# Grouped-attention heads on one core: output products between query rounds, another order in compression and in the first slots, and a norm with one power

**Profiler page.** The page is one execution under the profiler, slowest core; times in us unless marked ns, Lnnn a source line. Parts: engine busy times, 40 slices in busy tenths (PEclk is TensorE's granted clock), DMA queues, the critical chain, the costliest instruction groups (busy, mean ns, idle before and its releaser), DMA issues. The chain is left out here.

```text
span 2305.3 us, 50519 instructions
## 1 busy us (share of the span) xinstructions
PE 2070.0 (90%) x21632; PEld 1435.3 (62%) x21632; DVE 1375.6 (60%) x2280; ACT 1110.3 (48%) x2024; POOL 409.3 (18%) x329
## 2 busy tenths in 40 slices
PE   6768758999689999886869999999999999999997
PEld 1122327888433333543658887888888888888886
DVE  6869754454545555356456666666666666666665
ACT  0046022322245555212546666666666666666664
POOL 0000132221000000002322222121221312212211
PEclk9979879999789999878899999999999999999998
DMA  9900032221220000001200010100101000010000
GB/s 389 398 9 0 22 106 64 68 60 40 97 74 0 0 0 0 17 10 45 118 1 1 23 38 23 38 1 23 37 23 38 23 16 23 23 38 1 1 1 10
DMA packets 24694, 109.35 MB, mean 47 GB/s; under 512 B 2724, under 2 KB 11972, under 8 KB 16832
## 3 DMA queue, kind: packets, MB, share of 16 engines
q1 hardware_dynamic: 24520, 106.78, 12.7%
HBM read 89.41 MB, written 0.56 MB: 39 GB/s over the span
## 5 line engine op out<-in xcount | busy, mean ns | idle before, releaser
L2653 PE MATMUL gh_psH<-gh_w,gh_zT 128*128 128x256 f32 x2048 | 479.6, 382 | 0.7 <-DVE g_hacc L2613 0.7
L2653 PEld LDWEIGHTS gh_psH<-gh_w,gh_zT 128*128 128x128 f32 x2048 | 374.1, 190 | 68.3 <-issue 25.1
L2485 POOL TENSOR_TENSOR gh_p<-gh_p,gh_tot 128x800 f32<-128x800 f32 x128 | 192.4, 1525 | 841.4 <-DVE gh_tot L2601 841.4
L2636 PEld LDWEIGHTS gh_psR<-g_xT,gh_qkv 128*128 128x128 f32 x2016 | 238.0, 191 | 22.5 <-issue 21.8
L2636 PE MATMUL gh_psR<-g_xT,gh_qkv 128*128 128x128 f32 x2016 | 250.8, 283 | 1.0 <-DVE gh_v L2592 1.0
L2514 ACT ACTIVATE gh_sq<-gh_zT 128x2048 f32<-128x2048 f32 x64 | 237.3, 3708 | 2.5 <-DVE gh_dred L2556 2.5
L2503 ACT ACTIVATE gh_qT<-gh_psR 128x512 f32<-128x512 f32 x252 | 150.9, 599 | 79.6 <-PE gh_psR L2636 79.6
L2545 ACT ACTIVATE gh_pT<-gh_psR 100x512 f32<-100x512 f32 x256 | 139.3, 595 | 95.1 <-PE gh_psR L2662 95.1
L2537 ACT ACTIVATE gh_zT<-gh_psS 128x512 f32<-128x512 f32 x128 | 75.7, 595 | 213.1 <-PE gh_psS L2727 213.1
L2573 DVE TENSOR_REDUCE gh_top<-gh_psS 128x16 f32<-128x1600 f32 x64 | 116.8, 1824 | 96.8 <-PE gh_psS L2684 96.8
L2599 DVE TENSOR_REDUCE gh_tot<-gh_p 128x16 f32<-128x1600 f32 x64 | 116.5, 1820 | 76.2 <-ACT gh_p L2532 76.2
(11 more groups left out here) (490 smaller groups left out, 3328.5 us busy)
## 6 DMA issues: line engine op xcount, KB each, us to landing
gene_ring<-in_genes SPq DMA_DIRECT2D x39, 1120.0 KB, 11.9
gh_w<-in_g_w SPq DMA_DIRECT2D x8, 2048.0 KB
delta_y_rolled<-delta_y SPq DMA_DIRECT2D x32, 448.0 KB
gh_qkv<-in_g_qkv SPq DMA_DIRECT2D x8, 1224.5 KB, 5.4
lstm_w<-in_lstm SPq DMA_DIRECT2D x1, 4608.0 KB, 14.6
lstm_maskB<-lstm_mask_rows SPq DMA_DIRECT2D x4, 1024.0 KB, 13.3
delta_w<-in_delta SPq DMA_DIRECT2D x1, 1408.0 KB, 7.1
g_pre<-in_g_pre SPq DMA_DIRECT2D x1, 1405.0 KB
```

The source lines that it names most:

```text
L2485: nc.gpsimd.tensor_tensor(PR[:, spans, :, :], PR[:, spans, :, :], tot[:, spans, :].unsqueeze(3).broadcast_to([P, SPANS // 2, 4, LATENT]), ...
L2636: ins = mm(to[:, h * P:(h + 1) * P], G[:, group % 2, lo:lo + GDIM], XT[:, tile * P:(tile + 1) * P], start=True, stop=True)
L2653: ins = mm(psH[:, 0:FF2], zT[:, t.v % 2, h, :, :].rearrange("p r t -> p (r t)"), W1[:, t.out_group % 2, h, :], start=h == 0, stop=h == GHE ...
```

**Timings so far.**

| | before |
|---|---|
| median of 3 runs | 2308.47 us (2307.88 to 2309.16) |
| profiled execution | 2307.12 us, span 2305.3 us, mean granted clock 0.95 |
| PE (TensorE) busy | 2070.0 us, 90% of the span |
| DVE (VectorE) busy | 1375.6 us, 60% |
| ACT (ScalarE) busy | 1110.3 us, 48% |
| POOL (GpSimd) busy | 409.3 us, 18% |
| compression, 1133.8 to 1170.6 us | 36.8 us |
| heads, 1170.9 to about 2248 us | a slot of 16.6 us, 64 units |
| PE busy from 1500 to 1800 us | 298.80 of 300.00 us, granted clock 1.00 |
| PE busy from 1173 to 1210 us | 24.71 of 37.00 us, granted clock 0.87 |

**Task.**

```python
def _l2norm(x, d):
    n = jnp.maximum(jnp.linalg.norm(x, axis=-1, keepdims=True), 1e-12)
    return x / n * d ** 0.5
b, s, d = x.shape                       # x is _layernorm(h): mean taken off, divided by the spread
xn = _l2norm(x, d) * gamma_norm
q = (xn @ Wq_w + Wq_b).reshape(b, s, G, H, DQK)
kv = xn @ Wkv_w + Wkv_b
k, v = (kv[..., :G * DQK], kv[..., G * DQK:])
w = jax.nn.silu(k @ aw1_w + aw1_b) @ aw2_w + aw2_b
w1 = jax.nn.softmax(w, axis=-1) / s
w2 = jax.nn.softmax(w, axis=-2) / L * LSW
w = (w1 + w2) / (1.0 + LSW)
kc = jnp.einsum('bsd,bsl->bld', k, w).reshape(b, L, G, DQK)
vc = jnp.einsum('bsd,bsl->bld', v, w).reshape(b, L, G, DV)
qk = jnp.einsum('bsghd,blgd->bghsl', q, kc) * (1.0 / DQK ** 0.5)
att = jax.nn.softmax(qk, axis=-1)
z = jnp.einsum('bghsl,blgd->bsghd', att, vc).reshape(b, s, G * H * DV)
zn = _l2norm(z, G * H * DV) * wz_g1
h1 = jax.nn.silu(zn @ wz_w1 + wz_b1)
```

**Patch.**

1. The norm of compression takes one power of the product of both variances, in place of two powers and a product of them (`NormBoth`).
2. In compression the two bias products (`aw2_row`) stand before the transposes of the tokens. Two query rounds stand before the transposes of `tk`, and two behind them, ahead of the product for `bqk`. The first unit's scores with the keys (`aps`, `AT`) are computed at the end of compression.
3. In the first two slots the queries of the next unit come right behind the score products, the exponential comes before the copy of the coefficients `BT`, and VectorE takes the sum of the exponentials before the next scores and the values. Slot 0 asks for one set of queries (before: two), slot 1 for two (before: one).
4. The 16 output products are cut into (6, 5, 1, 2, 2): 6 stand between the keys and the values of a new group, 5 before the value product, 1 between the second and the third query round, and 2 and 2 among the transposes as before.

```diff
+class NormBoth:
+
+    def __init__(self, c, name, stack, second_eps, floor, width):
...
+    def statistics(self, o, src):
...
+        floor = self.floor / self.width
+        v.tensor_scalar(self.least[:, :], self.mean_var[:, :, 1], floor, floor * LN_EPS, ALU.mult, ALU.add)
+        o.after(v.tensor_scalar(self.total[:, :], self.mean_var[:, :, 1], 1.0 + self.second_eps,
+                                self.second_eps * LN_EPS, ALU.mult, ALU.add))
+        v.tensor_tensor(self.total[:, :], self.total[:, :], self.least[:, :], ALU.max).then_inc(self.s_total, 1)
+
+    def power(self, pool):
+
+        pool.wait_ge(self.s_total, 1)
+        self.c.nc.gpsimd.tensor_tensor(self.both[:, :], self.total[:, :], self.c.half_neg[:, 0:TILES], ALU.pow
+                                       ).then_inc(self.s_both, 1)
+
+    def apply(self, dve, dst, src, s_tile):
+
+        v = self.c.nc.vector
+        dve.wait_ge(self.s_both, 1)
...
-        norm = NormTwice(c, "gc_n", st, 0.0, NORM_FLOOR ** 2)
+        norm = NormBoth(c, "gc_n", st, 0.0, NORM_FLOOR ** 2, float(P))
...
@@ -2248,11 +2290,11 @@
                 a(QT[:, 4 * r:4 * r + 4, :].rearrange("p h t -> p (h t)"), bank(2 + r), ACT.Copy
                   ).then_inc(s["read"], 1)
 
+            act.wait_ge(s["sub"], 1)
+            a(tk[:, :, :], tk[:, :, :], ACT.Exp).then_inc(s["exp"], 1)
             act.wait_ge(s["kbqps"], 1)
             a(kbq_b[:, :], psM[:, 1, P:2 * P], ACT.Copy).then_inc(s["kbq"], 1)
             a(kbq[:, :], psM[:, 0, P:2 * P], ACT.Copy).then_inc(s["kbq"], 1)
-            act.wait_ge(s["sub"], 1)
-            a(tk[:, :, :], tk[:, :, :], ACT.Exp).then_inc(s["exp"], 1)
             act.wait_ge(s["kzero"], 1)
             first_keys(0)
...
-            v.tensor_tensor(bqk[:, :, :], psM[:, :, :].rearrange("p a (i n) -> p (a i) n", n=P),
-                            kbq_b[:, :].unsqueeze(1).broadcast_to([P, TILES, P]), ALU.add)
+            o.after(v.tensor_tensor(bqk[:, :, :], psM[:, :, :].rearrange("p a (i n) -> p (a i) n", n=P),
+                                    kbq_b[:, :].unsqueeze(1).broadcast_to([P, TILES, P]), ALU.add))
+            dve.wait_ge(s["aps"], 1)
+            v.tensor_tensor(AT[:, :].rearrange("p (h t) -> p h t", t=PLACES),
+                            psT[:, 0:GHEADS * PLACES].rearrange("p (h t) -> p h t", t=PLACES),
+                            bqk[:, 0, 0:GHEADS].unsqueeze(2).broadcast_to([P, GHEADS, PLACES]), ALU.add)
...
@@ -2331,11 +2377,11 @@
                 mm(psM[:, 0, 0:LATENT], w("wk")[:, g * P:(g + 1) * P], aw1, start=g == 0, stop=g == GROUPS8 - 1)
                 ins = mm(psM[0:LATENT, 1, 0:1], aw1, w("bk")[:, g:g + 1], start=g == 0, stop=g == GROUPS8 - 1)
             ins.then_inc(s["mps"], 1)
-            transpose_tokens(c, pe, psT, X, s["x"], s["xps"])
             row_one = w("one", 1).broadcast_to([1, P])
             for half in range(2):
                 mm(psX[:, half, :, 0:LATENT], row_one,
                    w("aw2_row", 1).unsqueeze(1).broadcast_to([1, TILES // 2, LATENT]), start=True, stop=False)
+            transpose_tokens(c, pe, psT, X, s["x"], s["xps"])
...
             for r in range(2):
                 round_(r, projected)
+            for r in range(2, 4):
+                round_(r, queries)
             pe.wait_ge(s["p1"], 1)
             for i in range(TILES):
                 ins = tr(psW[0:LATENT, i * P:(i + 1) * P], tk[:, i, :], c.ident[:, :])
             ins.then_inc(s["p1ps"], 1)
+            for r in range(4, 2 + ROUNDS):
+                round_(r, queries)
             pe.wait_ge(s["kbq"], 2)
             for i in range(TILES):
                 ins = mm(psM[:, i // 4, i % 4 * P:(i % 4 + 1) * P], XT[:, i * P:(i + 1) * P], kbq[:, :],
                          start=True, stop=True)
             ins.then_inc(s["bqkps"], 1)
-            for r in range(2, 2 + ROUNDS):
-                round_(r, queries)
             pe.wait_ge(s["wl"], 1)
             flat = wl[:, :, :].rearrange("p b t -> p (b t)")
             for i in range(TILES):
                 ins = tr(psX[:, i // 4, i % 4, 0:LATENT], flat[:, i * P:(i + 1) * P], c.ident[0:LATENT, 0:LATENT])
             ins.then_inc(s["wlps"], 1)
+            pe.wait_ge(s["read"], 2 + ROUNDS)
+            for par in range(2):
+                for q in range(SPANS):
+                    ins = mm(psT[q * 32:(q + 1) * 32, 0:GHEADS * PLACES],
+                             KT[:, par, :, :, :].rearrange("p n r t -> p (n r t)")[:, q * 32:(q + 1) * 32],
+                             QT[:, :, (2 * q + par) * PLACES:(2 * q + par + 1) * PLACES], start=par == 0, stop=par == 1)
+            ins.then_inc(s["aps"], 1)
...
@@ -2430,20 +2484,21 @@
             def __init__(self, v, base):
                 self.v, self.base = v, base
                 self.opens, self.mids, self.closes = v < UNITS, 1 <= v <= UNITS, v >= 2
-                self.leads, self.asks = v + 1 < UNITS, v + 2 < UNITS
+                self.leads, self.early, self.asks = v + 1 < UNITS, v < 2, 1 <= v < UNITS - 2
                 self.preps = self.asks and (v + 2) % TILES == 0
...
-                self.prep_at = base
-                self.ask_at = base + 2 * self.preps
+                self.prep_at = base + ROUNDS * self.early
+                self.ask_at = self.prep_at + 2 * self.preps
                 self.turn_at = self.ask_at + ROUNDS * self.asks
                 self.end = self.turn_at + SPANS * self.opens
-                self.pieces = (4, 4, 8, 0) if v == UNITS else (GHEADS, 0, 0, 0) if v > UNITS else (0, 12, 2, 2)
-
-        slots, base = [], ROUNDS
+                self.pieces = (4, 4, 0, 0, 8, 0) if v == UNITS else (0, GHEADS, 0, 0, 0, 0) if v > UNITS \
+                    else (0, 6, 5, 1, 2, 2)
+
+        slots, base = [], 0
         for v in range(UNITS + 2):
             slots.append(Slot(v, base))
...
@@ -2524,12 +2583,11 @@
                             ins = a(KT[:, par, q * ROWS // 4:(q + 1) * ROWS // 4, par, :], rows[:, :, par, :],
                                     ACT.Identity, bias=g(nxt, "bk"))
                         ins.then_inc(s["read"], 1)
-                if t.v < 2:
-                    for r in range(ROUNDS):
-                        asked(t.ask_at, r)
                 if t.opens:
                     act.wait_ge(s["sub"], t.v + 1)
                     a(PR[:, :, :, :], PR[:, :, :, :], ACT.Exp).then_inc(s["exp"], 1)
+                if t.v == 1:
+                    coefficients(t)
                 if t.mids:
                     act.wait_ge(s["zps"], t.v)
                 for r in range(ROUNDS):
@@ -2538,7 +2596,7 @@
                               psS[:, r, :].rearrange("p (r h t) -> p r h t", r=2, h=GHEADS), ACT.Copy)
                         if r == 1:
                             z.then_inc(s["zact"], 1)
-                    if t.asks and t.v >= 2:
+                    if t.asks:
                         asked(t.ask_at, r)
...
             for t in slots:
...
                                     ).then_inc(s["sub"], 1)
-                if t.leads:
...
-                if t.fills:
-                    v.tensor_tensor(bvp[:, :, :], g(t.filled, "bv").unsqueeze(1).broadcast_to([P, 2, GDIM]),
...
+                if t.leads and not t.early:
+                    next_scores(t)
+                if t.preps:
+                    values(t)
                 if t.opens:
                     dve.wait_ge(s["exp"], t.v + 1)
                     v.tensor_reduce(tot[:, :, :], PR[:, :, :, :], AX, ALU.add).then_inc(s["total"], 1)
                     dve.wait_ge(s["total"], t.v + 1)
                     v.reciprocal(tot[:, :, :], tot[:, :, :]).then_inc(s["inv"], 1)
+                if t.early:
+                    next_scores(t)
+                if t.v == 0:
+                    values(t)
...
-            def queries(u, first, vread):
+            def queries(u, first, vread, t):
                 group, tile = u // TILES, u % TILES
                 for r in range(ROUNDS):
+                    if r == 2 and t is not None:
+                        out_heads(t, 3)
...
@@ -2670,11 +2738,11 @@
                                  QT[:, :, row * PLACES:(row + 1) * PLACES], start=par == 0, stop=par == 1)
                 ins.then_inc(s["aps"], 1)
 
-            scores(0)
             for t in slots:
                 out_heads(t, 0)
                 if t.opens:
-                    pe.wait_ge(s["aT"], t.v + 1)
+                    if t.v:
+                        pe.wait_ge(s["aT"], t.v)
...
                     ins.then_inc(s["sps"], 1)
-                if t.v == 0:
-                    queries(1, 0, 0)
+                if t.early:
+                    queries(t.v + 1, t.base, 0, None)
                 if t.leads:
-                    pe.wait_ge(s["read"], t.base - SPANS if t.v else t.base)
+                    pe.wait_ge(s["read"], t.base + ROUNDS if t.early else t.base - SPANS)
                     scores(t.v + 1)
...
                     for q in range(2):
```

(97 more changed lines are left out.)

**Predicted.** The prediction took TensorE to bound the heads from the third slot on. Its terms, 5.5 + 2 + 7.5 - 0.8 + 4.2 + 3 = 21.4 us, gave 2287 us, with a range of 2281 to 2294 us.

**Outcome.** The kernel now needs 1.3% less time.

The changed kernel takes 2276.7 us (median of 4 runs, 2274.66 to 2278.53) where the kernel before takes 2308.18 us (median of 4 runs, 2303.34 to 2309.16). The ratio is put at 0.9868, 95% interval 0.985 to 0.9885.

A forecast was written before the change was run, and what follows sets the result against it.

The forecast's parts named there:

- the estimate of 0.05 us for the query rounds: In each of 61 slots, an output product between query rounds hides a bank's reading: 0.05 us each, 3 us.
- The keys: Where a new group's keys and values are projected: seven waits for the keys go behind output products, 4.2 us.
- Compression with the scores made ahead: In compression: 5.5 us together from bias products, norm and clock, and about 2 us from the first scores made ahead.
- bias products: In compression: moved ahead of the transposes, they fill the wait for the norm, and 3.0 us leave the path.
- the norm: In compression: one power of 8 columns instead of 16, and two small VectorE steps fewer, save 1.7 us.
- the clock in the products with M: In compression: shorter idle may keep the clock up for L2342, 3.62 us at low clock; half counted, 0.8 us.
- the first scores made ahead: At the end of compression: the first output of scores lets slot 0 start with L2684, about 2 us.
- Slot 0: First head slot: the exponential starts some 5.5 us in, transposes near 11.6 us; 15.6 instead of 23.2 us, 7.5 us less.
- Slot 1: Second head slot: it has a query set more and loses 0.8 us.
- The strongest way to slower: All 61 slots: each new seam between output and query products costs TensorE 0.5 us, 30 us, about 2317 us; slower 0.02.

**Why the prediction was right in its direction and too small in its sum.**

The prediction was that TensorE bounds the heads, that the change gains only where TensorE stands or runs slowly, and that the gain is 5.5 us in compression, 2 us by the scores made ahead, 7.5 us in slot 0 less 0.8 us in slot 1, 4.2 us at the keys and 3 us in the query rounds: 21.4 us, 2287 us, range 2281 to 2294 us. Measured were 2276.7 us, 31.5 us below the kernel before. The gains lie where TensorE stood or ran slowly, as forecast. Most sizes were too small, the sign of slot 1 was wrong, and the moved query rounds at the end of compression and slot 2 had no term.

**The main cause is where the output products stand: 14.7 of the 31.5 us.** The single product between the second and third query round is worth 0.145 us in each of 60 slots, 8.7 us (with it moved back ahead of the values' product, ordinary slots went from 16.455 to 16.600 us and the kernel to 2286.8 us, with 1.6 us of that in a slow slot 1). The six products between keys and values are worth 0.86 us in each of 7 slots, 6.0 us (with none between them the slots took 20.82 instead of 19.96 us, the kernel 2284.3 us). Both hide a wait of TensorE for a PSUM bank that ScalarE has yet to read: shown for the keys, and for 0.087 of the 0.145 us in the query rounds.

**The step that failed most is the estimate of 0.05 us for the query rounds: 3 us forecast, 8.7 measured.** That is 5.7 of the 10.1 us by which the forecast gain fell short. The 0.05 us stood without a source, where the trace of the kernel before had a number: ScalarE's readings of the third and fourth round started 0.98 us apart, in the first slots 0.89 us. TensorE's own row showed the four rounds without idle time, so the ends given for its products hid the wait. That most of it is the reading is shown: with ScalarE's second copy put behind its second reading, and no product moved, the slot took 16.513 instead of 16.600 us. The last 0.06 us were not isolated.

**The keys: 4.2 forecast, 6.0 measured.** The wait was read off PE's row, 7 times 0.6 us. The weight loads of the same products stood idle for 1.4 us each, and the slot paid 0.86 us. The idle time of the product's row was too small here, as it begins at the modelled end of the product before; the length of the slot is the measure.

**Compression with the scores made ahead: 7.5 forecast, 9.0 measured.** Four terms were nearly right: 3.0 us of bias products (3.0 forecast), 1.8 us of the norm (1.7), 1.0 us of the clock in the products with M (0.8) and 1.9 us by the first scores made ahead (2). The missing 1.2 us had no term. Before, the last transposes of compression stood behind four query rounds and came 2.16 us after VectorE's result that they need; with the rounds moved ahead they came 0.92 us after it. What the clock can do was not foreseen at all. With the bias products behind the transposes and the new norm kept, the first scores came 40.7 us after the start of compression, against 29.6 us in the changed kernel and 38.7 us in the kernel before; the kernel took 2286.0 us. So with the new norm and that order compression was slower than before: TensorE's granted clock stayed at 0.50, 1.2 GHz, for 27 us, although its rows show it busy all the time from the transposes on. Why so long is open: the kernel before had the same order of bias products and transposes, and a longer idle time ahead of them (3.45 instead of 1.62 us), and its clock was back in less than 9 us. With the new order and the norm of before the first scores came after 32.3 us and the kernel took 2278.9 us. The order is therefore worth 11.0 us with the new norm, more than all that compression gave. The Trainium skill, page "TensorE: Matmul & The Clock Gate", section "What's actually happening", says that a gate lets through half or all of the clock's pulses by how busy the engine has recently been. The two levels agree with this trace, 0.50 and 1.00; that busy time in the rows does not tell when the clock returns is what the 27 us show.

**Slot 0: 7.5 forecast, 6.7 measured.** The mechanism was right: the exponential starts 5.3 us into the slot, 5.5 were forecast. The transposes start 12.4 us into it, 11.6 were forecast, and ran at a granted clock of 0.58. The values came late: VectorE's product of two operands in SBUF for their bias took 1.69 us beside GpSimd's multiply, 0.41 us elsewhere. With that product ahead of the sum slot 0 took 13.9 instead of 16.5 us. The Trainium skill, page "SBUF — State Buffer", section "Who interferes with whom", states that a VectorE instruction with two SBUF inputs contends with a GpSimd instruction that reads SBUF. The trace agrees: the product started 0.12 us after GpSimd's first multiply (1172.41 us) and ended 0.32 us after its second had begun (1173.90 us), while the four products behind it, with one of their two tensor operands in PSUM, took 2.73 us although the first two ran beside GpSimd's second multiply; in the kernel before they took 2.73 us with GpSimd idle.

**Slot 1: 0.8 us of loss forecast, 1.3 us of gain measured, and slot 2 gained another 0.9.** The further query set costs slot 1 nothing: it fills the wait of 4.8 us for GpSimd that stood ahead of the transposes, which begin 12.80 us into the slot instead of 13.12. The prediction had no term for the clock in these slots. Slot 1's transposes ran at 0.50 before and at 1.00 after, 3.72 and 2.76 us to the next scores. Of slot 2's gain 0.145 us are those of its query rounds. With the first slots' old order put back and the rest left, slots 0 to 2 took 56.3 us instead of 48.5 us (57.3 us before) and the kernel 2284.0 us: the order is worth 7.8 us. The length of slot 1 is not stable: 15.56 us in this trace, 17.0 to 17.1 us in three kernels with the same products of TensorE in slots 0 and 1, where the low clock lasted into it. So part of the gain that slot 1 shows may be luck.

**The strongest way to slower, 0.5 us for each new seam between products, did not happen.** An output product between the rounds took 0.44 us from start to start, as in a run of them.

**What to carry to other kernels.**

When an engine looks fully busy, compare the start-to-start times of what reads its output in the steady state with an undisturbed stretch of the same work: 0.09 us of difference, times the number of slots, is a gain that no list of waits showed here. Put independent products between a product and the next use of its PSUM bank, and give each seam one piece. Before adding up a new order from old rows, look at the granted clock at which they ran: the two bias products took 3.03 us at 0.50 and 1.61 us at 1.00. Fill the wait ahead of a serial stretch with work that has to be done anyway.

**What the runs showed of the hardware.**

- The low clock can outlast the idle time that went before it by far: 1.6 us of idle time ahead of the transposes, then 27 us at 0.50 with TensorE busy in 9.00 of 9.00 us, and the same on two chips (40.66 us to the first scores both times). With bias products of 1.6 us in that idle time it was back less than 4.6 us after the transposes began, and in the kernel before, after 3.45 us of idle time, in less than 9 us. A longer idle time did not mean a longer low clock.
- VectorE's busy time rose by 17.8 us, to 1393.4 us, in a faster kernel. The additions to `g_dacc`, two operands in SBUF, went from 414 to 726 ns on average. Alone they take 0.29 us in both kernels. Beside GpSimd's scaling of W1 they took 0.65 us (21 of 64) before and 1.07 to 1.72 us (28 of 64) after. No wait of TensorE in the heads goes back to them.
- Ordinary slots repeat to 0.02 us within a trace and between kernels that share their order, so slot lengths settle differences of 0.1 us that times of whole runs, spread over 4 us, do not.
